# Reordered last stages of a two-phase attention kernel, and an earlier minimum in its first phase

### What is the reference?

```
q, k, v = split_heads(x @ Wq.T + bq), split_heads(x @ Wk.T + bk), split_heads(x @ Wv.T + bv)
# data_n = data * d**-0.25; dd = data_n @ proj.T; diag = 0.5 * sum(data_n**2)
# stab = rowwise max(dd) for q, ONE max over everything for k
qf = ratio * (exp(dd_q - diag_q - stab_q) + 1e-4)
kf = ratio * (exp(dd_k - diag_k - stab_k) + 1e-4)
out = (qf @ (kf.T @ v)) / (qf @ sum_n kf)
x = layernorm(x + out @ Wo.T + bo)
# groups of 16 tokens (64 per batch): mean, attention among the groups (16 heads), spread to the 16 tokens
groups = x.reshape(b, 64, 16, d).mean(axis=2)
Q, K, V = groups @ Fq, groups @ Fk, groups @ Fv
out_g = softmax(Q @ K.T / sqrt(16)) @ V @ Fo
x = layernorm(x + spread(out_g))
```

### What does the change do?

In the first phase VectorE reduces the minimum row ahead of the first remainder. Behind the last chunk the five generic steps are gone; every engine gets a written-out order. The last chunk's second denominators and numerators go to banks 0 and 1, and `y` to banks 2 and 3; the spread results of the last two batches (`f6`) go to other banks. VectorE takes part of the products and rows that GpSimd and ScalarE had, the last batch is normed and stored in two halves, and TensorE runs `spare` products, whose results nobody reads.

```diff
             def step1(c, par, front=True, back=True):
-                if front:
-                    low(c, 0)
                 if back:
                     dve.wait_ge(s["crr"], c)
                     dve.tensor_reduce(crow[:], bank[96:97, SB, P:2 * P], AX, ALU.min).then_inc(s["crd"], 1)
                 if front:
+                    low(c, 0)
                     low(c, 1)
...
-            for c in range(last, NC + 5):
+            for c in range(last, NC):
...
+        LAST, L15 = NC - 1, B - 1
+        END_NUM, END_DEN = 1, 0
+        END_Y = [2, 3]
+        END_F6 = {B - 2: [DN, TB, NB, DN], B - 1: [0, 1, 2, 3]}
...
+            store(B - 3)
+            store(B - 2)
+            for n in range(2):
+                sp.wait_ge(ended[n], 4)
+                sp.dma_start(ov[B - 1][:, 4 * n:4 * n + 4, :], X1[1][:, 4 * n:4 * n + 4, :]).then_inc(stored, 16)
...
+            bnorm(LAST, 0)
+            pl.wait_ge(s["f2n"], B - 1)
+            pl.tensor_tensor(sc[:], sc[:], rs[:].unsqueeze(2).to_broadcast([P, 8, NG]), ALU.mult).then_inc(s["f2a"], 1)
+            ln1(LAST)
+            ln2(B - 2)
+            ot_free(B - 2)
+            out_norm(X1[0], range(0, 4))
+            for n in range(2):
+                half = slice(4 * n, 4 * n + 4)
+                pl.wait_ge(s["f6ve"], B + n)
+                pl.tensor_tensor(rstd2[:, half], rstd2[:, half], mhalf[:, 0:4], ALU.pow).then_inc(s["f6rs0"], 1)
...
+            bln(LAST, 0)
+            brec(LAST, 0)
+            bln(LAST, 1, None, END_DEN)
+            brec(LAST, 1)
+            bnewton(LAST, 0)
+            f2(B - 2)
+            bnewton(LAST, 1)
+            x1_out(LAST - 1, X1[1], 0, 8 * (B - 2), [0, 1])
+            f3(B - 2)
+            pl1(LAST - 1)
+            pl2(LAST - 1, 0)
+            f4(B - 2)
+            f5(B - 2)
+            x1_out(LAST, X1[1], 1, 8 * (B - 2), [0, 1])
...
+            bcheck(LAST, 0)
+            bnum(LAST, 0)
+            dve.wait_ge(s["f6rs"], B - 2)
+            dve.wait_ge(stored, 16 * (B - 3))
+            out_rows(X1[1], range(4, 8))
+            bcheck(LAST, 1, END_DEN)
+            bnum(LAST, 1, END_NUM)
...
+            dve.tensor_tensor(oT[:, 1, :], nrec[1], rden[1], ALU.mult).then_inc(s["xt2"], 1)
+            x1_rows(LAST - 1, 0)
+            f2b(B - 2)
+            bz(LAST, 1, 0, END_Y)
...
+            bmoments(LAST)
+            f5(B - 2)
+            x1_rows(LAST, 1)
+            f6(B - 2, 0, X1[0], END_F6[B - 2])
+            f6(B - 2, 1, X1[0], END_F6[B - 2])
+            f6stats(B - 2, X1[0], range(0, 4))
+            f1(B - 1)
+            f6(B - 2, 2, X1[0], END_F6[B - 2])
+            f6(B - 2, 3, X1[0], END_F6[B - 2])
+            f2a(B - 1)
+            f6stats(B - 2, X1[0], range(4, 8))
+            f2b(B - 1)
+            dve.wait_ge(s["f2n"], B)
+            dve.tensor_tensor(sc[:], sc[:], rs[:].unsqueeze(2).to_broadcast([P, 8, NG]), ALU.mult).then_inc(s["f2a"], 1)
...
+            out_rows(X1[0], range(4, 8))
+            f5(B - 1)
+            f6(B - 1, 0, X1[1], END_F6[B - 1])
+            f6(B - 1, 1, X1[1], END_F6[B - 1])
+            half_stats(0)
+            f6(B - 1, 2, X1[1], END_F6[B - 1])
+            f6(B - 1, 3, X1[1], END_F6[B - 1])
+            half_stats(1)
...
+            def spare(n, bk=TB):
+                for _ in range(n):
+                    pe.matmul(bank[:, bk, :], wsplit["wq"][0][:, 0, 0:P], kq[0][:, 0, :], start=True, stop=True)
...
+            pe.wait_ge(s["be"], 4 * LAST + 4)
+            for bk, m in ((END_DEN, denS), (END_NUM, ctxS)):
...
+            spare(14)
+            pe.wait_ge(s["bot"], 2 * LAST + 1)
+            pe.wait_ge(s["xt2"], 1)
+            for n in range(2):
+                for t in range(2 * n, 2 * n + 2):
+                    for g in range(EH):
+                        last = pe.matmul(bank[:, END_Y[n], (t % 2) * E:(t % 2 + 1) * E],
+                                         oT[:, g, t * P:(t + 1) * P], wos[:, g, :], start=g == 0, stop=g == EH - 1)
+                last.then_inc(s["byr"], 1)
+            f3(B - 2)
+            pool_rows(LAST - 1, 0)
+            spare(1, 0)
+            pe.wait_ge(s["f3d"], B - 1)
+            pool_turn(LAST - 1)
+            f4(B - 2, LAST - 1)
+            spare(1, 0)
+            f5(B - 2)
+            spare(3, 0)
...
+            for n in range(3):
+                spread(B - 2, n)
+            spare(6, 0)
+            pe.wait_ge(s["f6z"], 4 * (B - 2) + 2)
+            spread(B - 2, 3)
+            pool_rows(LAST, 1)
+            spare(2, 0)
+            pool_turn(LAST)
+            spare(2, 0)
+            f1(B - 1)
+            spare(5, 0)
+            f2(B - 1)
+            pe.wait_ge(s["bz"], 2 * LAST + 2)
+            spare(15, 0)
+            f3(B - 1)
...
+            for n in range(4):
+                spread(B - 1, n)
```

More of the change, by code:

```diff
@@ L169, in performer_kernel @@
             bdd be bnr bln brc brt bru bna bot byr bz bst bve bve0 brs brs0 bx1 plr pld p2r p2d
-            f1r f1q f1d f2r f2m f2s f2e f2t f2n f2a f3r f3d f4r f4d f5r f5d f5l f6r f6z f6st f6ve f6ve0 f6rs f6rs0 f6o gsum""".split()
+            f1r f1q f1d f2r f2m f2s f2e f2t f2n f2a f3r f3d f4r f4d f5r f5d f5l f6r f6z f6st f6ve f6ve0 f6rs f6rs0 f6o gsum xt2 halfA halfB""".split()
         s = {n: sem(n) for n in names}
@@ L177, in performer_kernel @@
         stored = sem("stored")
+        ended = [sem(f"ended{i}") for i in range(2)]
         def need_on(eng, sem_, n):
@@ L317, in _ @@
             run_steps(sp, step2, NC - 5)
-            sp.wait_ge(stored, 16 * B)
+            store(B - 3)
[3 more added lines that the diff above has]
+                sp.dma_start(ov[B - 1][:, 4 * n:4 * n + 4, :], X1[1][:, 4 * n:4 * n + 4, :]).then_inc(stored, 16)
+            sp.wait_ge(stored, 16 * (B + 1))
         @block.gpsimd
@@ L424, in _ @@
             run_steps(pl, step2)
+            bnorm(LAST, 0)
[9 more added lines that the diff above has]
+                pl.tensor_tensor(rstd2[:, half], rstd2[:, half], mhalf[:, 0:4], ALU.pow).then_inc(s["f6rs0"], 1)
+                pl.wait_ge(s["f6rs0"], B + n)
+                pl.tensor_tensor(nmr2[:, half], nmean2[:, half], rstd2[:, half], ALU.mult).then_inc(s["f6rs"], 1)
+                if n == 0:
+                    pl.wait_ge(s["f6rs"], B)
+                    for t in (2, 3):
+                        pl.tensor_scalar(X1[1][:, t, :], X1[1][:, t, :], rstd2[:, t:t + 1], nmr2[:, t:t + 1],
+                                         ALU.mult, ALU.add).then_inc(ended[0], 1)
         @block.scalar
@@ L557, in bias, with bln @@
                 act.activation(bhl[:, 0, :], bank[:, TB, 0:P], ACT.Identity).then_inc(s["abH"], 1)
-            def bln(d, g, ctx_b=None):
+            def bln(d, g, ctx_b=None, bk=DN):
                 act.wait_ge(s["bnr"], 2 * d + g + 1)
@@ L563, in bln @@
                     act.wait_ge(s["k2d"], ctx_b + 1)
-                act.activation(rden[g], bank[:, DN, :], ACT.Ln, bias=ssum[:, 2 + g:3 + g]).then_inc(s["bln"], 1)
+                act.activation(rden[g], bank[:, bk, :], ACT.Ln, bias=ssum[:, 2 + g:3 + g]).then_inc(s["bln"], 1)
             def brec(d, g):
@@ L635, in _ @@
             run_steps(act, step2)
+            bln(LAST, 0)
[12 more added lines that the diff above has]
+            x1_out(LAST, X1[1], 1, 8 * (B - 2), [0, 1])
+            pl1(LAST)
+            pl2(LAST, 1)
+            f1(B - 1)
+            f2(B - 1)
+            f3(B - 1)
+            f4(B - 1)
+            f5(B - 1)
+            for n, tiles in enumerate(((0, 1), (4, 5))):
+                act.wait_ge(s["f6rs"], B + n)
+                for t in tiles:
+                    act.activation(X1[1][:, t, :], X1[1][:, t, :], ACT.Identity, bias=nmr2[:, t:t + 1],
+                                   scale=rstd2[:, t:t + 1]).then_inc(ended[n], 1)
         @block.vector
@@ L779, in f2b, with bcheck, bnum @@
                 dve.reciprocal(rs[:], sm[:]).then_inc(s["f2n"], 1)
-            def bcheck(d, g):
+            def bcheck(d, g, bk=DN):
                 dve.wait_ge(s["brc"], 2 * d + g + 1)
-                dve.scalar_tensor_tensor(nrec[g], bank[:, DN, :], ssum[:, 2 + g:3 + g], rden[g], ALU.add,
+                dve.scalar_tensor_tensor(nrec[g], bank[:, bk, :], ssum[:, 2 + g:3 + g], rden[g], ALU.add,
                                          ALU.mult).then_inc(s["brt"], 1)
-            def bnum(d, g):
+            def bnum(d, g, bk=NB):
                 dve.wait_ge(s["brt"], 2 * d + g + 1)
-                dve.scalar_tensor_tensor(rden[g], bank[:, NB, :], ssum[:, g:g + 1], rden[g], ALU.add,
+                dve.scalar_tensor_tensor(rden[g], bank[:, bk, :], ssum[:, g:g + 1], rden[g], ALU.add,
                                          ALU.mult).then_inc(s["bna"], 1)
@@ L819, in f5, with f6 @@
                                   ALU.subtract).then_inc(s["f5l"], 1)
-            def f6(b, n, buf):
+            def f6(b, n, buf, banks=F6_BANK):
                 dve.wait_ge(s["f6r"], 4 * b + n + 1)
```

(109 more changed lines are left out.)

### Where does the old version spend its time?

The page is one execution under the profiler, slowest core; times in us unless marked ns, Lnnn a source line. Parts: engine busy times, 40 slices in busy tenths (PEclk is TensorE's granted clock), DMA queues, the critical chain, the costliest instruction groups (busy, mean ns, idle before and its releaser), DMA issues.

```text
span 1303.1 us, 35222 instructions
## 1 busy us (share of the span) xinstructions
PE 1140.4 (88%) x14100; PEld 826.6 (63%) x14100; DVE 875.1 (67%) x1800; ACT 764.8 (59%) x1240; POOL 418.0 (32%) x451
## 2 busy tenths in 40 slices
PE   2999999999999878989899989989899989989862
PEld 2888888888888755656556656656556655656541
DVE  2666767676666536577777777777777776777733
ACT  3666766666666435565655656665655665665520
POOL 3121211212121013234344344344344344344324
PEclk9999999999999889999999999999999999999965
DMA  6424242433333322213222322322222322321001
GB/s 210 147 99 145 97 141 100 133 108 129 112 125 117 114 88 70 96 56 97 102 88 86 111 87 90 106 87 94 101 87 93 102 87 85 110 87 60 7 33 65
DMA packets 59053, 128.58 MB, mean 99 GB/s; under 512 B 4080, under 2 KB 45552, under 8 KB 50816
## 3 DMA queue, kind: packets, MB, share of 16 engines
q1 hardware_dynamic: 58304, 125.79, 28.8%
q0 software_dynamic: 704, 2.17, 0.4%
HBM read 73.42 MB, written 54.53 MB: 98 GB/s over the span
## 4 chain that ended last, share of the span: by engine, by line
PE 52%; DVE 26%; issue 11%; POOL 5%; ACT 4%; DMA 2%; SPq 1%; ACTq 0%; DVEq 0%; POOLq 0%
PE bank L925 9%; PE bank L1142 8%; DVE stab L753 6%; PE bank L1128 6%; PE bank L998 5%; PE bank L914 4%; PE bank L916 3%; PE bank L915 3%; DVE negc L660 3%; DVE bst L848 3%; PE bank L1177 2%; DVE bst L829 2%; PE bank L1110 2%; DVE vw L790 2%; POOL ef L387 2%
## 5 line engine op out<-in xcount | busy, mean ns | idle before, releaser
L925 PE MATMUL bank<-pbH,kq 64*128 64x256 f32 x2048 | 228.2, 297 | 39.5 <-DVE stab L753 33.8
L925 PEld LDWEIGHTS bank<-pbH,kq 64*128 64x128 f32 x2048 | 171.8, 186 | 110.8 <-DVE stab L753 68.1
L551 ACT ACTIVATE e<-bank 128x1024 f32<-128x1024 f32 x128 | 124.1, 1021 | 145.1 <-PE bank L1114 145.1
L476 ACT ACTIVATE ef<-bank,negc 128x1024 f32<-128x1024 f32 x128 | 142.8, 1116 | 75.2 <-DVE negc L660 74.2
L753 DVE TENSOR_REDUCE stab<-bank 128x16 f32<-128x1024 f32 x128 | 153.1, 1215 | 29.5 <-PE bank L925 29.5
L660 DVE TENSOR_REDUCE negc<-bank 128x1 f32<-128x1024 f32 x128 | 150.7, 1219 | 15.3 <-PE bank L925 14.9
L925 PE MATMUL bank<-pbN,kq 64*128 64x256 f32 x1024 | 145.0, 279 | 0.0
L1142 PE MATMUL bank<-wos,oT 128*128 128x256 f32 x512 | 126.1, 390 | 2.3 <-POOL oT L368 2.3
L368 POOL TENSOR_TENSOR oT<-vw 128x512 f32<-128x512 f32 x64 | 82.1, 1282 | 106.1 <-DVE vw L790 55.3
L337 POOL COPY xsum<-xsp 128x2 f32 (+1 forms) x32 | 5.9, 184 | 339.1 <-ACT xHL L448 339.1
L1142 PEld LDWEIGHTS bank<-wos,oT 128*128 128x128 f32 x512 | 95.6, 194 | 21.4 <-POOL oT L368 6.4
(11 more groups left out here) (161 smaller groups left out, 2669.8 us busy)
## 6 DMA issues: line engine op xcount, KB each, us to landing
xsplit<-xHL SPq DMA_DIRECT2D x32, 1024.0 KB, 4.8
xHL<-xsplit SPq DMA_DIRECT2D x32, 1024.0 KB, 4.9
xs<-in_xt SPq DMA_DIRECT2D x32, 512.0 KB, 5.6
xs<-in_x SPq DMA_DIRECT2D x32, 512.0 KB, 6.0
out<-ef SPq DMA_DIRECT2D x16, 1024.0 KB, 9.1
bias_rows<-bhl SPq DMA_DIRECT2D x32, 128.0 KB, 1.7
bst<-bias_rows SPq DMA_DIRECT2D x128, 16.0 KB
wvsum<-in_wvs POOLq DMA_DIRECT2D x1, 512.0 KB, 6.9
```

Source lines behind the costliest of these rows:

```text
L476: act.activation(ef[par][:, t, :].rearrange("p (g e f) -> p e g f", g=EH, e=2), bank[:, b:b + 2, :].rearrange("p e (g f) -> p e g f", g=EH ...
L551: act.activation(e2[g][:, 2 * jj:2 * jj + 2, :], bank[:, 2 * jj:2 * jj + 2, :], ACT.Exp).then_inc(s["be"], 1)
L925: last = pe.matmul(bank[:, b + e, cols_], k_[h_, g, rows_], p_[h_, :], start=n == 0, stop=n == 2)
```

### How fast was the old version?

| | |
|---|---|
| runs | 1304.03, 1305.76, 1305.90 us |
| profiled execution | 1304.94 us, span 1303.1 us |
| mean granted TensorE clock | 0.965 |
| busy: TensorE | 1140.4 us (88%) |
| busy: VectorE | 875.1 us (67%) |
| busy: ScalarE | 764.8 us (59%) |
| busy: GpSimd | 418.0 us (32%) |
| chain that ended last | TensorE 52%, VectorE 26%, issue 11%, GpSimd 5%, ScalarE 4%, DMA 2% |

### Faster or slower?

The edit saved 2.2% of the run time.

The changed kernel takes 1274.97 us (median of 4 runs, 1273.79 to 1279.08) against 1305.83 us in the same series: ratio 0.9776, 95% interval 0.9757 to 0.9795, or 30.9 us less. The profiled execution took 1274.51 us (span 1272.7 us) against 1304.94 us.

A forecast was written before the change was run, and what follows sets the result against it. The prediction held that the kernel waits more than it computes: TensorE bounds the first phase but stops each step, and the tail is one chain with TensorE starved at half clock. 1305.8 - 17 - 17 = 1271 us, range 1262 to 1283.

The forecast's parts named there:

- First phase, the mechanism: First phase: TensorE stops once per step for the minimum row, which VectorE reduces only after the first remainder; wait 0.51 us.
- First phase, the size: First phase: the wait of 0.51 us plus a little issue goes, about 0.55 x 31 = 17 us.
- The slower side named there: First phase: minimum row later than rounded keys, some 0.3 us a step, tail gain eaten; 1315 us, chance of slower 0.03.
- the softmax scaling: Tail: the softmax scaling no longer waits behind GpSimd's rows, -3 us.
- halves of the output product that run back to back, overlapping statistics and shared rows: Tail: output product's halves run back to back, statistics overlap and rows are shared, -5 us.
- a pooled product that stands behind three spreads: Tail: the pooled product now stands behind three spreads of the batch before, +3 us.
- the clock: Tail: spare products keep TensorE's clock up, -4 us.
- the halves of the last batch: Tail: halves on three engines shorten the last rows and the store, -4 us.
- queueing on VectorE: Tail: the single terms leave -19 us, counted as 17 for new queueing on VectorE.
- when the output product starts: Tail: free banks and VectorE's order let the output product begin at about 1240.5 instead of 1246.8, -6 us.

### Why was the prediction right?

The kernel got 30.9 us faster (1305.83 to 1274.97 us), from two parts of about equal size. TensorE no longer waits 0.51 us for the row of minima in each step of the first phase (13.15 to 12.69 us a step, 14.4 us in 31). And the part behind the mark, which is the start of the last chunk's first denominators, shrank from 71.3 to 54.2 us in the two profiled executions; a second trace of the old tail (the run with the first-phase edit alone) took 70.5 us and one of the new tail (the run with the minimum behind both remainders) 55.6 us, so the gain there is 14.9 to 17.1 us. The forecast was 1271 us (1262 to 1283), as 17 us in each part; its terms, 1305.8 - 17 - 17, come to 1271.8.

- **First phase, the mechanism: right.** The forecast said that TensorE stands still for the minimum, which VectorE reduced only after a remainder that waited for ScalarE. With this edit alone the kernel took 1287.52 against 1303.43 us (ratio 0.9869, interval 0.9847 to 0.9890). Moved the other way, behind both remainders, the reduction left TensorE 1.17 us idle instead of 0.51, and a step took 13.81 us. Waits of 0, 0.51 and 1.17 us gave steps of 12.69, 13.15 and 13.81 us.
- **First phase, the size: a little high.** The forecast took the 0.51 us of wait plus some issue, 0.55 us a step; the step gave 0.465. The wait did vanish, but the 24 feature products on the chain took 1.75 us instead of 1.67 to 1.68: ScalarE's squares, which the second half of them needs, now ended at 308.50, just before that half began. That those cost the 0.08 us is argued from the trace, not tested.
- **The slower side named there did not occur.** The forecast's way to end slower was a row of minima that comes later than the keys that ScalarE rounds. It does not: its matmul ended at 304.16, ScalarE's first rounded keys at about 304.32 (303.63 + 0.69).
- **Tail, the single terms: right in kind, uncertain in size.** One trace each, with one thing undone: norming and storing the last batch in one piece on GpSimd cost 4.6 us behind the last spread (forecast 4); the softmax scaling put back behind GpSimd's rows 4.9 us (forecast 3); no spare products 3.4 us (forecast 4); the second denominators back in the first ones' banks 2.4 us. Against the second trace of the new tail the last three are 3.5, 2.0 and 1.0 us. They need not add up; none of them is the whole.
- **Tail, the sum: 17 against 14.9 to 17.1 us, and partly luck.** The forecast gave 5 us for halves of the output product that run back to back, overlapping statistics and shared rows, and took back 3 for a pooled product that stands behind three spreads. From the start of the output product to the last batch's pooled product (the sums over its groups of tokens) it took 13.3 us before (1246.83 to 1260.17) and 13.3 us after (1228.57 to 1241.86): nothing in place of 2. From there to the end 42.9 us became 30.8, 12.1 us against 11 forecast for the clock, the scaling and the halves of the last batch. With the output product 4.9 us earlier instead of 6, the 2 us that the forecast set aside for queueing on VectorE made up for the rest.
- **Tail, the step that was off: when the output product starts, and how fast it runs.** The forecast had it start 8.7 us behind the mark (1240.5 less 1231.8), 6 us earlier than before; it started 10.1 us behind it, 4.9 us earlier. VectorE was the bound as foreseen, but its four output rows took 2.71 us: one of them took 1.38 us while GpSimd ran a product. The forecast also counted on the spare products to keep the clock up. The two halves did run back to back, but the 16 matmuls took 5.38 us, at a clock of 0.68 over that stretch. The spare products in front of it ended 2.65 us before it: without any spares it took 5.53 us, and in the run with the second denominators back in the first ones' banks, in which they ended 0.70 us before it, 3.69 us. That the shorter gap did it is argued from that one trace, where the denominators had moved too.
- **Where the clock did come back.** Between the output product and the last spread the granted clock was 1.00 (1234 to 1260) in the changed kernel, 0.94 in the second trace of the new tail and 0.70 without spares; before the change it was 0.50 from 1260 to 1285, with 14.00 of these 25 us of TensorE busy. The Trainium skill says in "TensorE: Matmul & The Clock Gate", What's actually happening, that the lower level is the default and that activity releases it; the trace agrees, 0.70 against 0.94 and 1.00 with nothing but unread products added. The spares did not hold it to the end every time: in the second trace the clock was 0.80 between 35 and 40 us behind the mark, and one product there took 1.97 instead of 1.08 us.

### What carries over to other kernels?

When the bounding engine waits a little in every step, look at which short instruction releases it and what stands ahead of that one in its queue: swapping a 0.29 us reduction with a 0.75 us remainder was worth about as much as the whole rewritten ending (14.4 us by the steps against 14.9 to 17.1). At the end of a pipeline, where nothing is left to overlap, take the generic stages apart: move the one operation on the path off a queue that has other work, split the last norm and store among idle engines, and keep TensorE fed right up to the product that matters, since spares that ended 2.65 us before it helped nothing (5.38 us with them, 5.53 without). Compare such runs from a mark behind which the code differs, as the totals of two runs moved by more than a term of the sum, and take a second trace of the same code before a difference of 1 or 2 us is put down to an edit: here two such traces differed by 1.4 us.

### What did the runs show of the hardware?

- **VectorE rows beside GpSimd.** In the changed kernel, by its timeline:

```profile
1224.82 1.38 DVE L964 TENSOR_SCALAR ef<-ef,rstd,nmr 128x256 f32<-128x256 f32 x1
...
1224.64 1.41 POOL L378 TENSOR_TENSOR oT<-vw 128x512 f32<-128x512 f32 x1 [0.21 <-ACT vw L602]
```

  The line runs eight times, and the shortest took 0.40 us; this row ended 0.15 us behind GpSimd's product, which had started first. With the last chunk's second denominators back in the first ones' banks no product of GpSimd lay beside these four rows, and they took 1.74 us instead of 2.71. The Trainium skill, "SBUF — State Buffer", Who interferes with whom, says that VectorE and GpSimd share a pair of ports, and that where a VectorE instruction in a two-port mode meets one of GpSimd, the one that issues first holds the pair for its whole instruction and blocks the other; the trace agrees with it for this row (1.38 us against 0.40), though no run shows which mode the row was in.
- **The same code at different clocks.** From one bias write to the next a second-phase step of the longer kind took 24.5 us as a rule and 26.1 to 26.2 us a few times. In the changed kernel one such step (766.14 to 792.32) had a clock of 0.68 between 786 and 790; in the four microseconds before, TensorE had been busy 2.10 of 4.00 us. Which steps this hits, and how many, differs from run to run. It is only part of why the mark lay anywhere from 1213.5 to 1221.3 us: the earliest of these runs stood 3.2 us ahead of the changed kernel's at the first bias write already (455.86 against 459.10), which no run explains. The same holds behind the mark: between 35 and 40 us behind it TensorE was busy 3.18 of 5.00 us at a clock of 1.00 in the changed kernel, and 3.17 of 5.00 us at 0.80 in the run with the minimum behind both remainders, whose code there is the same.
